# Gathering the experts' tokens in blocks of 128 slots that run over the experts' borders

**Trace summary.** How to read it: one execution, slowest core, us unless ns; L and a number is a source line. 1 busy time by engine, 2 the same in 40 slices (tenths; PEclk the granted TensorE clock), 3 DMA queues, 4 the chain that set the end, 5 groups by cost and what they waited for, 6 DMA issues and landing times. The chain is left out here.

```text
span 566.5 us, 9493 instructions
## 1 busy us (share of the span) xinstructions
PE 521.5 (92%) x3346; PEld 396.0 (70%) x3346; DVE 231.4 (41%) x602; ACT 219.5 (39%) x533; POOL 223.0 (39%) x223
## 2 busy tenths in 40 slices
PE   4999999999999999997899779799999999999996
PEld 3878887888878887886655456666666665666674
DVE  5223321333033321446677759922323322322127
ACT  2632243324432243334477544334433343334310
POOL 2721031103110031002476304557777777777500
PEclk9999999999999999998899879899999999999999
DMA  8389921100110000000000020028999999999276
GB/s 274 115 303 374 305 95 37 39 1 26 48 37 0 0 0 1 0 1 0 1 1 2 1 75 2 0 82 275 281 299 285 281 299 278 278 270 280 82 264 274
DMA packets 35062, 74.58 MB, mean 132 GB/s; under 512 B 5056, under 2 KB 10762, under 8 KB 34770
## 3 DMA queue, kind: packets, MB, share of 16 engines
q1 hardware_dynamic: 28882, 62.04, 34.0%
q0 software_dynamic: 6144, 12.08, 7.3%
HBM read 59.93 MB, written 14.68 MB: 132 GB/s over the span
## 5 line engine op out<-in xcount | busy, mean ns | idle before, releaser
L413 POOL TENSOR_TENSOR w_lo<-w_raw,w_hi 128x1024 fp32r<-128x1024 f32 x16 | 38.1, 2391 | 168.4 <-ACT w_hi L546 168.4
L1339 PE MATMUL ps<-wgu_s,xeT 128*96 128x352 f32 x256 | 86.3, 459 | 0.0
L506 POOL DMA_INDIRECT xe<-h_rows,src_row x64 | 63.3, 990 | 26.7 <-issue 15.9
L512 POOL DMA_INDIRECT y_rows<-oe,dst_row x64 | 61.0, 954 | 24.9 <-issue 13.1
L990 DVE COPY xeT<-ps 128x192 f32<-128x192 f32 x64 | 22.9, 358 | 116.3 <-PE ps L1331 116.3
L1355 PE MATMUL ps<-wd_s,heT 96*96 96x256 f32 x256 | 65.7, 380 | 0.0
L1339 PEld LDWEIGHTS ps<-wgu_s,xeT 128*96 128x96 f32 x256 | 41.5, 163 | 23.6
L1067 PE MATMUL ps<-w_hi,xT_hi 128*128 128x512 f32 x128 | 53.6, 419 | 0.0
L1067 PE MATMUL ps<-w_hi,xT_lo 128*128 128x512 f32 x128 | 50.2, 392 | 0.0
L1067 PE MATMUL ps<-w_lo,xT_hi 128*128 128x512 f32 x128 | 50.0, 391 | 0.0
L575 ACT ACTIVATE k_s<-ps 128x512 f32<-128x512 f32 x32 | 19.1, 598 | 70.8 <-PE ps L1067 70.8
(11 more groups left out here) (176 smaller groups left out, 999.6 us busy)
## 6 DMA issues: line engine op xcount, KB each, us to landing
wgu_s<-in_wgu SPq DMA_DIRECT2D x64, 352.0 KB, 6.6
wd_s<-in_wd SPq DMA_DIRECT2D x64, 176.0 KB
y_rows<-zeros SPq DMA_DIRECT2D x16, 384.0 KB, 12.0
y_t<-y_rows SPq DMA_DIRECT2D x8, 768.0 KB, 11.3
w_raw<-in_wq SPq DMA_DIRECT2D x4, 512.0 KB, 5.9
w_raw<-in_wk SPq DMA_DIRECT2D x4, 512.0 KB, 3.9
w_raw<-in_wv SPq DMA_DIRECT2D x4, 512.0 KB, 4.7
w_raw<-in_wo SPq DMA_DIRECT2D x4, 512.0 KB, 3.6
```

Of the source, the lines that this page charges most:

```text
L413: pool.tensor_tensor(w_lo[:, part, :], w_raw[:, part, :], w_hi[:, part, :].bitcast(F32), ALU.subtract).then_inc(s["w_lo_ready"], 1)
L506: pool.indirect_dma_start(xe[:, e % RING, :], None, h_rows, bass.IndirectOffsetOnAxis(ap=src_row[:, e:e + 1], axis=0), bounds_check=row_bo ...
L512: pool.indirect_dma_start(y_rows, bass.IndirectOffsetOnAxis(ap=dst_row[:, e:e + 1], axis=0), oe[:, e % RING, :], None, bounds_check=y_boun ...
L1339: ins = pe.matmul(ps[0:CAP, e % 2, 0:2 * M], xeT[:, e % 2, k, :], wgu_s[:, e % RING, k * 2 * M:(k + 1) * 2 * M], start=(k == 0), stop=(k = ...
```

**Timings so far.**

| what | value |
|---|---|
| median of 3 runs | 566.59 us (564.33 to 567.78) |
| the profiled execution | 568.32 us, its span 566.5 us |
| TensorE busy | 521.5 us (92%) |
| GpSimd busy | 223.0 us (39%) |
| first and last gather issued | 370.4 us, 524.9 us |
| one gather: issue on GpSimd, median | 0.976 us |
| issue to landing of a gather, median | 6.1 us (2.6 to 7.8) |
| first token transposition, last down matmul | 375.5 us, 536.4 us |

**Computes.**

```python
# T = 1024 tokens, E = 64 experts, K = 6 per token, C = 96 slots per expert, M = 176
topk_w, topk_i = jax.lax.top_k(tmp_scores, K)
flat = topk_i.reshape(-1)
pos = jnp.sum(jnp.cumsum(oh, axis=0) * oh, axis=-1) - 1     # oh = one_hot(flat, E)
slot = flat * C + jnp.minimum(pos, C - 1)
tok = jnp.arange(T * K) // K
buf = jnp.zeros((E * C, H), x.dtype).at[slot].set(x[tok]).reshape(E, C, H)
g = jnp.einsum('ech,emh->ecm', buf, Wg)
u = jnp.einsum('ech,emh->ecm', buf, Wu)
out = jnp.einsum('ecm,ehm->ech', jax.nn.silu(g) * u, Wd).reshape(E * C, H)
yk = out[slot].reshape(T, K, H)
y = jnp.sum(yk * topk_w[..., None].astype(yk.dtype), axis=1)
```

**Modification.** The 64 x 96 slots are taken as one row of 6,144 and gathered in 48 blocks of 128; three blocks hold four experts. The table of source rows is laid out anew by nine VectorE operations where one was. Each block is transposed as a whole into a ring of 6 x 128 columns, from which an expert's matmuls take their 96. The scatters stay one per expert, and the expert's matmuls keep their shapes.

```diff
--- before.py
+++ after.py
@@ -45,6 +45,10 @@
 MSP = 3
 MSW = MSP * P
 RING = 8
+BLOCKS = E * CAP // P
+XRING = 8
+TRING = 6
+TCOLS = TRING * P
 PRING = 6
 HEADS = 4
 UNITS = B * 4
@@ -198,12 +202,12 @@
         sh_y = ctx_s
         part_f, code_i, tile_i, src_f, dst_f, row_f = [
             sb(n, [CAP, E], I32 if n[-1] == "i" else F32) for n in "part_f code_i tile_i src_f dst_f row_f".split()]
-        src_row = sb("src_row", [CAP, E], I32)
         dst_row = sb("dst_row", [CAP, E], I32)
         over_s = sb("over_s", [E, D])
-        xe = sb("xe", [CAP, RING, D])
+        xe = sb("xe", [P, XRING, D])
+        src_block = sb("src_block", [P, BLOCKS], I32)
         oe = sb("oe", [CAP, RING, D])
-        xeT = sb("xeT", [P, 2, KT, CAP])
+        xeT = sb("xeT", [P, KT, TCOLS])
         he_a = sb("he_a", [CAP, 2, M])
         heT = sb("heT", [MHP, 2, 2, CAP])
         sh_s = sb("sh_s", [P, 2, MS])
@@ -256,7 +260,7 @@
         s = {n: sem(n) for n in names}
         wgu_loaded = [sem(f"wgu_loaded{i}") for i in range(RING)]
         wd_loaded = [sem(f"wd_loaded{i}") for i in range(RING)]
-        gathered = [sem(f"gathered{i}") for i in range(RING)]
+        gathered = [sem(f"gathered{i}") for i in range(XRING)]
         scattered = [sem(f"scattered{i}") for i in range(RING)]
         y_loaded = [sem(f"y_loaded{j}") for j in range(TILES)]
         w_loaded = [sem(f"w_loaded{n}") for n in "qkvo"]
@@ -317,6 +321,10 @@
 
             at_least(eng, s["av_made"], u // 2 - 1)
             copy(pT_s[:, u // 2 % 2, u % 2 * 2 + i, :, :].rearrange("p k n -> p (k n)"), ps[:, PT[i], :]).then_inc(pT_moved[i], 1)
+
+        def blocks_of(e):
+
+            return (CAP * (min(e, E - 1) + 1) + P - 1) // P
 
         def y_of_tile(j):
 
@@ -501,11 +509,12 @@
             row_bound = pool.to_reg(T - 1)
             y_bound = pool.to_reg(Y_ROWS + E - 1)
 
-            def gather(e):
-                at_least(pool, s["xeT_made"], e - RING + 1)
-                pool.indirect_dma_start(xe[:, e % RING, :], None, h_rows,
-                                        bass.IndirectOffsetOnAxis(ap=src_row[:, e:e + 1], axis=0),
-                                        bounds_check=row_bound, oob_is_err=False).then_inc(gathered[e % RING], 16)
+            def gather(n):
+
+                at_least(pool, s["xeT_made"], n - XRING + 1)
+                pool.indirect_dma_start(xe[:, n % XRING, :], None, h_rows,
+                                        bass.IndirectOffsetOnAxis(ap=src_block[:, n:n + 1], axis=0),
+                                        bounds_check=row_bound, oob_is_err=False).then_inc(gathered[n % XRING], 16)
 
             def scatter(e):
                 pool.wait_ge(s["oe_moved"], e + 1)
@@ -515,14 +524,17 @@
 
             pool.wait_ge(s["h_stored"], 16 * TILES)
             pool.wait_ge(s["y_zeroed"], 32 * TILES)
-            pool.wait_ge(s["src_ready"], 1)
-            for e in range(RING):
-                gather(e)
+            for n in range(XRING):
+                if n < 3:
+                    pool.wait_ge(s["src_ready"], n + 1)
+                gather(n)
             pool.wait_ge(s["dst_ready"], 1)
+            n = XRING
             for e in range(E):
                 scatter(e)
-                if e + RING < E:
-                    gather(e + RING)
+                while n < min(BLOCKS, XRING + (3 * (e + 1) + 3) // 4):
+                    gather(n)
+                    n += 1
 
         @block.scalar
         def _(act):
@@ -977,18 +989,25 @@
             link(nc.vector.tensor_scalar(part_f[:, :], tab_row, -1.0, None, ALU.add))
             link(nc.vector.scalar_tensor_tensor(out=src_f[:, :], in0=tile_i[:, :], scalar=float(P), in1=part_f[:, :],
                                                 op0=ALU.mult, op1=ALU.add))
-            nc.vector.tensor_scalar(src_row[:, :], src_f[:, :], 0.0, None, ALU.max).then_inc(s["src_ready"], 1)
+            by_four, three = src_f[:, :].rearrange("p (g r) -> p g r", r=4), src_block[:, :].rearrange("p (g c) -> p g c", c=3)
+            for c, r, first, rows, to in ((0, 0, 0, CAP, 0), (0, 1, 0, QUAD, 96), (1, 1, 32, QUAD, 0), (1, 1, 64, QUAD, 32),
+                                          (1, 2, 0, 2 * QUAD, 64), (2, 2, 64, QUAD, 0), (2, 3, 0, QUAD, 32), (2, 3, 32, QUAD, 64),
+                                          (2, 3, 64, QUAD, 96)):
+                ins = nc.vector.tensor_scalar(three[to:to + rows, :, c], by_four[first:first + rows, :, r], 0.0, None, ALU.max)
+                if (c, r, first) in ((0, 1, 0), (1, 2, 0), (2, 3, 64)):
+                    ins.then_inc(s["src_ready"], 1)
             link(nc.vector.scalar_tensor_tensor(out=dst_f[:, :], in0=part_f[:, :], scalar=float(YSTEP), in1=tab_code,
                                                 op0=ALU.mult, op1=ALU.add))
             link(nc.vector.scalar_tensor_tensor(out=row_f[:, :], in0=tile_i[:, :], scalar=float(P * YSTEP - YSTEP), in1=dst_f[:, :],
                                                 op0=ALU.mult, op1=ALU.add))
             nc.vector.scalar_tensor_tensor(out=dst_row[:, :], in0=row_f[:, :], scalar=slot_is_own[:, 0:1],
                                            in1=dst_base[:, :], op0=ALU.mult, op1=ALU.add).then_inc(s["dst_ready"], 1)
-            def move_xeT(e):
-                dve.wait_ge(s["xeT_made"], e + 1)
-                at_least(dve, s["gu_made"], e - 1)
-                nc.vector.tensor_copy(xeT[:, e % 2, :, :].rearrange("p k n -> p (k n)"),
-                                      ps[:, 2, 0:KT * CAP]).then_inc(s["xeT_moved"], 1)
+            def move_xeT(n):
+
+                dve.wait_ge(s["xeT_made"], n + 1)
+                at_least(dve, s["gu_made"], ((n - TRING + 1) * P - 1) // CAP + 1)
+                nc.vector.tensor_copy(xeT[:, :, n % TRING * P:(n % TRING + 1) * P],
+                                      ps[:, 2, 0:KT * P].rearrange("p (k n) -> p k n", k=KT)).then_inc(s["xeT_moved"], 1)
 
             def mult(e):
                 dve.wait_ge(s["silu_done"], e + 1)
@@ -997,8 +1016,8 @@
                                         ps[0:CAP, e % 2, M:2 * M].rearrange("p (k n) -> p k n", k=2),
                                         ALU.mult).then_inc(s["he_ready"], 1)
 
-            for e in range(3):
-                move_xeT(e)
+            for n in range(3):
+                move_xeT(n)
             mult(0)
             mult(1)
             def lay_weight(n):
@@ -1012,8 +1031,8 @@
                 nc.vector.tensor_tensor(x_s[:, two, :], x_s[:, two, :], sh_y[:, two, :], ALU.add).then_inc(s["sh_added"], 1)
 
             for e in range(E):
-                if e + 3 < E:
-                    move_xeT(e + 3)
+                for n in range(blocks_of(e + 2), blocks_of(e + 3)):
+                    move_xeT(n)
                 if e + 2 < E:
                     mult(e + 2)
                 if 4 <= e < 4 + TILES * PE_SUMS:
@@ -1324,19 +1343,19 @@
             shared_down(4)
             shared_down(5)
 
-            def transpose_tokens(e):
-                pe.wait_ge(gathered[e % RING], e // RING * 16 + 16)
-                at_least(pe, s["xeT_moved"], e)
+            def transpose_tokens(n):
+                pe.wait_ge(gathered[n % XRING], n // XRING * 16 + 16)
+                at_least(pe, s["xeT_moved"], n)
                 for k in range(KT):
-                    ins = pe.transpose(ps[:, 2, k * CAP:(k + 1) * CAP], xe[:, e % RING, k * P:(k + 1) * P], ident[0:CAP, 0:CAP])
+                    ins = pe.transpose(ps[:, 2, k * P:(k + 1) * P], xe[:, n % XRING, k * P:(k + 1) * P], ident[:, :])
                 ins.then_inc(s["xeT_made"], 1)
 
             def gate_up(e):
                 pe.wait_ge(wgu_loaded[e % RING], e // RING * 16 + 16)
-                pe.wait_ge(s["xeT_moved"], e + 1)
+                pe.wait_ge(s["xeT_moved"], blocks_of(e))
                 at_least(pe, s["he_ready"], e - 1)
                 for k in range(KT):
-                    ins = pe.matmul(ps[0:CAP, e % 2, 0:2 * M], xeT[:, e % 2, k, :], wgu_s[:, e % RING, k * 2 * M:(k + 1) * 2 * M],
+                    ins = pe.matmul(ps[0:CAP, e % 2, 0:2 * M], xeT[:, k, e * CAP % TCOLS:e * CAP % TCOLS + CAP], wgu_s[:, e % RING, k * 2 * M:(k + 1) * 2 * M],
                                     start=(k == 0), stop=(k == KT - 1))
                 ins.then_inc(s["gu_made"], 1)
 
@@ -1363,16 +1382,17 @@
 
             pe.wait_ge(s["dst_ready"], 1)
             pe.wait_ge(s["sh_moved"], TILES - 2)
-            for e in range(3):
-                transpose_tokens(e)
-                if e:
-                    gate_up(e - 1)
+            transpose_tokens(0)
+            transpose_tokens(1)
+            gate_up(0)
+            transpose_tokens(2)
+            gate_up(1)
             transpose_hidden(0)
             for e in range(E):
                 if e + 2 < E:
                     gate_up(e + 2)
-                if e + 3 < E:
-                    transpose_tokens(e + 3)
+                for n in range(blocks_of(e + 2), blocks_of(e + 3)):
```

(3 more changed lines are left out.)

**Predicted.** GpSimd's issues bound the loop before at 2.50 us per expert, TensorE after at 2.38 us. At most 8 us off the loop, less 1.5 us for DMA load, gave 6.5 us gained: 560.0 us, between 556.5 and 565.5.

**Effect.** Change in run time: -1.4%.

The median fell from 567.18 to 560.09 us (four runs each, 564.33 to 574.04 before and 558.10 to 561.05 after), 7.1 us less. The ratio of the means is 0.9855 with a 95% interval of 0.982 to 0.9891; the one run of 574.04 us weighs in it. Against the seven runs of the kernel before that were taken with the experiments (564.23 to 569.32 us, median 566.03) the median is 5.9 us lower. The profiled execution took 561.05 us with a span of 559.3 us, 7.2 us less than before.

What follows compares the result with a forecast made beforehand.

Steps and rivals of the forecast that it cites:

- The limit of the stage: Expert loop: GpSimd's indirect DMA issues set the pace before the change; TensorE becomes the limit after it.
- The pace of 2.50 us per expert: Expert loop before: GpSimd needs two issues of 1.25 us per expert, with TensorE 0.12 us behind at 2.38 us.
- The price of a wider gather: GpSimd's gather of 128 rows: issue between 0.95 and 1.27 us, so 2.19 or 2.43 us per expert.
- TensorE's pace and the wider transpositions: TensorE in the expert loop: 2.38 us per expert; fewer but wider transpositions bring no gain.
- The loop: First transposition to last down matmul: 152 us plus about 1 us, against 161 us, at most 8 us less.
- The DMA engines: Expert loop: 0.97 busy at 287 GB/s, asked for 301; weight ring absorbs most, 1.5 us off the gain.
- The total: Whole kernel: 6.5 us gained, 560.0 us, between 556.5 and 565.5; faster by over 1% at 0.57.
- The eight more VectorE operations: Start of the kernel: eight more small VectorE operations, hidden behind TensorE's other work.
- The longer reach: Gathers in the expert loop: eight blocks reach further ahead than eight experts did; no size given.
- The way to a slower kernel: Gather of 128 rows at 2.2 us with gap: GpSimd 2.9 us per expert, near 585 us; slower: 0.06.

**Why the prediction was right, and which of its terms was not.**

**The main cause.** The kernel before was held up by GpSimd, which could not issue its indirect DMAs fast enough: two per expert, which take 2.54 us by the distance of its gathers, where TensorE needs 2.38 us for an expert.

```profile
499.44 0.98 POOL L506 DMA_INDIRECT xe<-h_rows,src_row  x1 [0.31 <-issue]
...
501.98 0.98 POOL L506 DMA_INDIRECT xe<-h_rows,src_row  x1 [0.30 <-issue]
```

From its first scatter at 383.0 us to 529.6 us GpSimd had no gap longer than 0.31 us. The gathers slipped behind from expert to expert until, from 416 us on, TensorE stood waiting for tokens. The change takes 16 of the 128 issues away, and the loop over the experts, from the first token transposition to the last down matmul, shrinks from 160.9 to 153.0 us. With its gathers running only 8 experts ahead of their use, as before, the changed kernel kept the whole gain (560.34 us, loop 153.0 us); with 14 spare gathers of 32 rows added there, which bring 126 issues back and 448 rows beside the 6,144, it lost all of it (568.52 us, loop 160.9 us). Those 14 cost 14 x (0.944 + 0.30) = 17.4 us on GpSimd and 7.9 us of the loop.

**The limit of the stage: right.** The prediction read GpSimd as the limit from 32 issues per 40 us, though the page of the profile shows it 39% busy over the whole span and TensorE 92%. After the change TensorE is busy for 40.00 us of each 40 us from 400 to 520 us, and GpSimd waits 23.8 us for results. The pace of 2.50 us per expert that it gave GpSimd was a little short: 2.54 us were measured, so TensorE stood 0.16 us behind it and not 0.12. The predicted time didn't rest on that difference, as it started from the measured loop of 161 us.

**The price of a wider gather: near the cheap end of the two that were allowed.** The issue of a gather of 128 rows was put between no dearer than one of 96 (0.95 us) and in proportion to the rows (1.27 us). Measured are 0.947 us for 32 rows (the spare gathers), 0.976 for 96 and 1.034 for 128, each with a gap of 0.30 us: nearly all of the price is per issue. GpSimd now needs 0.923 + 0.30 us for the scatter and 0.75 x (1.034 + 0.30) for the gathers, 2.22 us per expert, less than TensorE. In the Trainium skill the page "DMA: Bandwidth & Descriptors", section "Anatomy of one DMA — SWDGE (gpsimd) path", says that many descriptors can be emitted before their added cost shows. These three durations agree. In the Trainium skill the page "Perfetto Trace Analysis", section "DMA Instruction — SWDGE (GPSIMD)", says that the instruction's end in the profile is the end of descriptor generation and not of the transfer. The trace agrees in that the transfer ends later: 1.034 us for the instruction, and a median of 5.9 us from issue to landing.

**TensorE's pace and the wider transpositions: right.** Fewer but wider transpositions of the tokens were taken as no gain. An expert with a block of 128 to transpose takes 2.44 us and one without 2.22 us, on the mean 2.385 us, against 2.38 us before where no gather held it up.

**The loop: at most 8 us was allowed, and 7.9 us came.** The stage behind it, which reads the scattered rows back, moved along: its first load starts at 532.96 us in place of 540.42 us.

**The DMA engines: the term that was wrong.** 1.5 us were taken off the gain, because a busy share of 0.97 at 287 GB/s was read as near the most that they can move. They moved 306 and 310 GB/s at a share of 0.96, which is what the same bytes ask for at the new pace (287 x 2.54 / 2.385 = 306 GB/s); no wait for weights or tokens shows in TensorE's waits from 380 to 530 us, and the term is 0 in the loop. This holds for the changed kernel: the kernel before, given 11 token buffers in place of 8, did wait 2.0 us for weights late in its loop.

**The total: in part luck.** With that term at 0 the prediction's own sum is 8 us. That the forecast of 6.5 us gained lies near the measured 7.1 us has other reasons. In the profiled pair the span fell by 7.2 us only, not 7.9, since the loop began 0.4 us later (375.9 against 375.5 us) and the work behind it took 0.3 us longer (30.4 against 30.1 us); neither was forecast. And the medians don't tell 6.5 from 8 us: the gain is 7.1 us against the four runs beside which the change was measured, and 5.9 us against the seven that were taken with the experiments. The later start is not the work of the new table: the VectorE operation that compares the slots, ahead of all that was changed, already began at 360.04 us in place of 359.61 us, and from there to the first token transposition it is 15.9 us in both. The eight more VectorE operations cost nothing on the path, as was said.

**The longer reach: named in the prediction, but not needed.** Eight blocks run 10.7 experts ahead, where eight buffers of one expert each ran 8 ahead. With 112 issues the loop takes 153.0 us with either lead. Where the count stays high, the lead does matter: with 126 issues the loop took 155.8 us at 10.7 experts and 160.9 us at 8, and the kernel before with 11 buffers, thus 11 experts ahead and with all its 128 issues, had a loop of 155.6 us in its profile. Its time of 564.76 us (ratio 0.9966, 0.9909 to 1.0024) doesn't prove a gain. In these runs a longer lead only put off the waits that too slow an issuer builds up, from about 416 to 481 us; the lower count removed them.

**The way to a slower kernel** was a gather of 128 rows at 2.2 us with its gap. It took 1.33 us. The 585 us given for that case don't follow from its 2.9 us per expert, as 64 x (2.9 - 2.5) = 26 us more would be near 592 us; they fit if the first eight gathers, issued ahead of the loop, are left out. No run tests it.

**What to carry to other kernels.**

Count the issues of the engine that starts the indirect DMAs, with the gap behind each, and hold them against the pace of the bottleneck in that stage; an average over the span hides it. Where the price is per issue, as here, put more rows into each issue, even across the borders of the work it serves. A deeper prefetch ring is a loan: it helps until the backlog has used it up, which here took about 65 us longer with 11 buffers than with 8.

**What the runs showed of the hardware that was not expected.**

The busy share of the DMA engines did not tell here what they could still take: 0.97 went with 287 GB/s before and 0.96 with 306 to 310 GB/s after, with the same transfers of weights and the same number of gathered and scattered rows. An indirect gather on GpSimd costs 0.947 us for 32 rows and 1.034 us for 128, under 0.1 us for four times the rows.
